# Attention unit: the transposition of the maxima ahead of the next unit's scores, with reordered VectorE and GpSimd steps and a second buffer

## The diff under test

On TensorE the transposition of the maxima is issued ahead of the next unit's scores. On VectorE the two steps of negation are issued ahead of the second and third steps of weighting. On GpSimd the subtraction is issued ahead of the addition. The buffer between weighting and addition exists twice, one for each half of the heads, and the weighting waits for the addition of two units back in place of the last one.

```diff
--- before.py
+++ after.py
@@ -610,7 +610,7 @@
         rec = beside(2 * 2 * HH, F32).rearrange("p (u n) -> p u n", u=2)
         ob = beside(2 * E, F32).rearrange("p (j n) -> p j n", j=2)
         oT = beside(2 * EC * P, F16).rearrange("p (s c n) -> p s c n", s=2, c=EC)
-        otmp = beside(2 * HH * D, F32)
+        otmp = [beside(2 * HH * D, F32) for _ in range(2)]
         S0, ST0, PO, OT, MI = 0, 2, 4, 6, 7
         (ld_s0, ld_s1, ld_s2, ld_s3, ld_v0, ld_v1, zeroed, qk_zeroed, sel_set, sel_done, scores, max_done, negm_done, m_T, m_copied, scoresT,
          exp_done, p_hi, p_split, pv_done, normed, o_T, o_hi, o_split, o_proj, x1_done, dchain, weighed) = sems(
@@ -709,17 +709,17 @@
 
                 def body(un):
                     pr, done = un.next(-1), un.next(-3)
+                    if pr.exists():
+                        pool.wait_ge(p_hi, pr.u + 1)
+                        nc.gpsimd.tensor_tensor(ph[:, pr.h, 1], prob[pr.h], ph[:, pr.h, 0], ALU.subtract)\
+                            .then_inc(p_split, 1)
                     if done.exists():
                         pool.wait_ge(weighed, done.u + 1)
                         if done.o >= 4:
                             pool.wait_ge(o_T, done.b - 1)
-                        t = otmp.rearrange("p (h k d) -> p h k d", h=HH, k=2)
+                        t = otmp[done.h].rearrange("p (h k d) -> p h k d", h=HH, k=2)
                         o = ob[:, done.j, done.h * HH * D:(done.h + 1) * HH * D].rearrange("p (h d) -> p h d", d=D)
                         nc.gpsimd.tensor_tensor(o, t[:, :, 0, :], t[:, :, 1, :], ALU.add).then_inc(normed, 1)
-                    if pr.exists():
-                        pool.wait_ge(p_hi, pr.u + 1)
-                        nc.gpsimd.tensor_tensor(ph[:, pr.h, 1], prob[pr.h], ph[:, pr.h, 0], ALU.subtract)\
-                            .then_inc(p_split, 1)
 
                 units(pool, body)
 
@@ -733,7 +733,7 @@
                     u, h = un.u, un.h
                     po = psb[PO + h][:, 0:HH * 2 * VW].rearrange("p (h k v) -> p h k v", h=HH, k=2)
                     r = rec[:, h, :].rearrange("p (h k) -> p h k", k=2)
-                    t = otmp.rearrange("p (h k d) -> p h k d", h=HH, k=2)
+                    t = otmp[h].rearrange("p (h k d) -> p h k d", h=HH, k=2)
                     if step == 0:
                         dve.wait_ge(pv_done, u + 1)
                         nc.vector.reciprocal(r, po[:, :, :, D]).then_inc(dchain, 1)
@@ -743,8 +743,8 @@
                             .then_inc(dchain, 1)
                     else:
                         dve.wait_ge(dchain, u * 2 + 2)
-                        if un.o >= 1:
-                            dve.wait_ge(normed, u)
+                        if un.o >= 2:
+                            dve.wait_ge(normed, u - 1)
                         nc.vector.tensor_tensor(t, po[:, :, :, 0:D], r.unsqueeze(3).broadcast_to([P, HH, 2, D]),
                                                 ALU.mult).then_inc(weighed, 1)
 
@@ -764,8 +764,6 @@
                         norm(done, 0)
                     if nx.exists():
                         maximum(nx, 1)
-                    if done.exists():
-                        norm(done, 1)
                     if nx.exists():
                         u, h = nx.u, nx.h
                         dve.wait_ge(max_done, u * 2 + 2)
@@ -774,12 +772,14 @@
                         nc.vector.tensor_scalar(negm[:, h, 0:2 * HH], mxu[:, h, :], -1.0 / MSC, None, ALU.mult)\
                             .then_inc(negm_done, 1)
                     if done.exists():
-                        norm(done, 2)
+                        norm(done, 1)
                     if nx.exists():
                         dve.wait_ge(negm_done, u * 2 + 1)
                         nc.vector.scalar_tensor_tensor(negm[:, h, 2 * HH:4 * HH], mxu[:, h, :], -1.0 / MSC,
                                                        negm[:, h, 0:2 * HH], ALU.mult, ALU.subtract)\
                             .then_inc(negm_done, 1)
+                    if done.exists():
+                        norm(done, 2)
                     x_of, ob_of = un.next(-8), un.next(-6)
                     if un.h == 0 and x_of.exists():
                         dve.wait_ge(o_proj, x_of.b + 1)
@@ -837,6 +837,13 @@
 
                 def body(un):
                     nx, done = un.next(1), un.next(-2)
+                    if un.exists():
+                        u, h = un.u, un.h
+                        pe.wait_ge(negm_done, u * 2 + 2)
+                        if un.o >= 1:
+                            pe.wait_ge(m_copied, u)
+                        nc.tensor.transpose(psb[MI][0:4 * HH, 0:P // 2].bitcast(F16), negm[:, h, :], identh[:, :])\
+                            .then_inc(m_T, 1)
                     if nx.exists():
                         pe.wait_ge(ld_s[nx.r], nx.turn * 48 + 48)
                         for hd in range(HH):
@@ -850,12 +857,6 @@
                                 last.then_inc(scores, 1)
                     if un.exists():
                         u, h = un.u, un.h
-                        pe.wait_ge(negm_done, u * 2 + 2)
-                        if un.o >= 1:
-                            pe.wait_ge(m_copied, u)
-                        nc.tensor.transpose(psb[MI][0:4 * HH, 0:P // 2].bitcast(F16), negm[:, h, :], identh[:, :])\
-                            .then_inc(m_T, 1)
-                    if un.exists():
                         pe.wait_ge(m_copied, u + 1)
                         for hd in range(HH):
                             head = h * HH + hd
```

## The computation

```python
def _L0_xattn_ref(query, key, value, Wq, Wk, Wv, Wo):
    qb, kb, vb = proj_blocks(query, Wq), proj_blocks(key, Wk), proj_blocks(value, Wv)
    qg, kg, vg = qb[:, :, rows], kb[:, :, cols], vb[:, :, cols]
    scores = jnp.einsum('bhpqd,bhpkd->bhpqk', qg, kg) * scale
    attn = jax.nn.softmax(scores, axis=-1)
    ob = jnp.einsum('bhpqk,bhpkd->bhpqd', attn, vg)
    acc = jax.ops.segment_sum(ob.transpose(2, 0, 1, 3, 4), rows, num_segments=nb)
    ...
    return out @ Wo.T

x = x + _L0_xattn_ref(_layernorm(x), ctx_1024, ctx_1024, Wq, Wk, Wv, Wo)
x = x + _L0_ffn_ref(_layernorm(x), gate_w, w1, w2)   # 8 experts, top 2
```

## Baseline

| | |
|---|---|
| time, median of 3 | 958.09 us (956.62 to 959.13) |
| profiled execution | 956.64 us, span 954.9 us |
| TensorE busy over the span | 721.1 us (76%) |
| VectorE, ScalarE, GpSimd busy | 639.7, 467.4, 358.1 us |
| granted TensorE clock, 172 to 361 us | 1.00 |
| busy in the 27 us from 226 us: TensorE, VectorE, ScalarE, GpSimd | 23.10, 20.76, 20.95, 20.18 us |
| exponential L811, mean of 128 | 758 ns |
| subtraction L721, mean of 64 | 2126 ns |
| from the copy L823 at 238.29 us to the weighting matmuls L879 at 239.74 us | 1.45 us |

### Its profile

How to read it: one execution, slowest core, us unless ns; L and a number is a source line. 1 busy time by engine, 2 the same in 40 slices (tenths; PEclk the granted TensorE clock), 3 DMA queues, 4 the chain that set the end, 5 groups by cost and what they waited for, 6 DMA issues and landing times. The chain is left out here.

```text
span 954.9 us, 26833 instructions
## 1 busy us (share of the span) xinstructions
PE 721.1 (76%) x9768; PEld 620.1 (65%) x9769; DVE 639.7 (67%) x1645; ACT 467.4 (49%) x720; POOL 358.1 (38%) x324
## 2 busy tenths in 40 slices
PE   1388764788888887442359999999999999999920
PEld 1255533677777776342149898989898989898920
DVE  5489985878787878677956565656565656454547
ACT  0577752777777777352234444444444444333300
POOL 0222202777777777240023333333333333333210
PEclk7599996999999999555569999999999999999975
DMA  9668873333333331122467511111111111111049
GB/s 301 227 221 299 299 246 96 84 79 80 77 80 76 80 77 42 45 89 79 143 207 269 173 44 44 44 40 46 38 49 42 44 39 45 40 48 43 25 164 363
DMA packets 124576, 108.00 MB, mean 113 GB/s; under 512 B 57741, under 2 KB 112015, under 8 KB 124528
## 3 DMA queue, kind: packets, MB, share of 16 engines
q1 hardware_dynamic: 117712, 89.68, 30.3%
q0 software_dynamic: 6816, 17.71, 5.9%
HBM read 77.73 MB, written 30.54 MB: 113 GB/s over the span
## 5 line engine op out<-in xcount | busy, mean ns | idle before, releaser
L1457 ACT ACTIVATE phase_region<-bank,zero,s_pre 128x512 f32<-128x512 f32 x142 | 110.4, 777 | 224.7 <-PE bank L1391 224.7
L1391 PE MATMUL bank<-phase_region,expert_weights 128*128 128x128 f16 x3408 | 205.4, 220 | 1.9 <-ACT phase_region L1449 1.9
L1413 PE MATMUL bank<-expert_weights,phase_region 128*128 x1704 | 205.4, 279 | 0.2
L1391 PEld LDWEIGHTS bank<-phase_region,expert_weights 128*128 x3408 | 199.2, 98 | 4.3 <-issue 2.4
L1413 PEld LDWEIGHTS bank<-expert_weights,phase_region 128*128 128x128 f16 x1704 | 167.0, 100 | 23.3 <-issue 0.8
L1343 POOL DMA_INDIRECT expert_out<-beside_region,attn_weights x71 | 71.9, 1013 | 269.7 <-DVE beside_region L1468 258.2
L721 POOL TENSOR_TENSOR phase_region<-phase_region 128x1024 f16<-128x1024 f32 x64 | 136.0, 2126 | 8.2 <-ACT phase_region L830 7.2
L1482 DVE TENSOR_SCALAR phase_region<-phase_region,s_hid 128x512 f16<-128x512 f32 x142 | 69.1, 487 | 91.5 <-ACT phase_region L1457 91.2
L753 DVE TENSOR_REDUCE beside_region<-bank 128x8 f32<-128x512 f32 x128 | 83.9, 658 | 48.1 <-PE bank L847 48.1
L1484 DVE SCALAR_TENSOR_TENSOR phase_region<-phase_region,s_hid 128x512 f16<-128x512 f32 x142 | 106.7, 751 | 5.1
L811 ACT ACTIVATE phase_region<-bank,pbias,s_attn 128x512 f32<-128x512 f32 x128 | 96.9, 758 | 0.3 <-POOL phase_region L721 0.3
(11 more groups left out here) (181 smaller groups left out, 1041.2 us busy)
## 6 DMA issues: line engine op xcount, KB each, us to landing
expert_weights<-in_L_ffn_w_dram SPq DMA_DIRECT2D x32, 1024.0 KB, 6.2
qk_split<-beside_region SPq DMA_DIRECT2D x64, 128.0 KB
phase_region<-qk_split SPq DMA_DIRECT2D x64, 128.0 KB, 2.4
expert_weights<-expert_out SPq DMA_DIRECT2D x8, 1024.0 KB, 13.1
v_split<-beside_region SPq DMA_DIRECT2D x8, 544.0 KB, 4.4
beside_region<-v_split SPq DMA_DIRECT2D x64, 68.0 KB, 2.3
expert_weights<-in_ctx_dram SPq DMA_DIRECT2D x4, 1024.0 KB, 10.5
residual<-in_x_dram SPq DMA_DIRECT2D x4, 1024.0 KB, 11.8
```

The source lines that it names most:

```text
L1391: last = nc.tensor.matmul(psb[tile.par * NQ + q][:, (f % SQ) * SLOTS:(f % SQ + 1) * SLOTS], w1_tile(e, a, c, f), xT[:, tile.par, 2 * s + c ...
L1413: last = nc.tensor.matmul(psb[4 + tile.par][:, 0:E], hid[:, tile.par, s, f, :], w2_tile(e, a, f), start=(n == 0), stop=(n == len(OUTPUT_TE ...
L1457: nc.scalar.activation(gel[:, q], psb[tile.par * NQ + q][:, :], ACT.Gelu, bias=zero1[:, :], scale=s_pre[:, :]).then_inc(gel_done, 1)
```

## Measured

Run time went up by 2.1%.

| | before | after |
|---|---|---|
| time, median | 957.94 us (956.62 to 959.13) | 977.59 us (976.73 to 979.13) |
| ratio | | 1.0207, 95% interval 1.0188 to 1.0226 |
| span of the profiled execution | 954.9 us | 975.0 us |
| VectorE busy | 639.7 us | 690.1 us |
| copies L823, first to last | 161.31 to 373.8 us | 162.9 to 395.81 us |

The kernel became 2% slower. The loss lies in the attention: (7.44 - 6.81) x 32 pairs is 20.2 us, and the medians differ by 19.65 us. VectorE, whose instructions are the same in number and shape, is busy for 50.4 us more. One of the eleven executions of the control further down (the kernel before with its small operands moved) ran at a granted clock of 0.705, lower than all others, and took 1081.6 us, so it is compared with none.

What follows compares the result with a forecast made beforehand. Bound: a TensorE-ScalarE ring in program order. Gaps save 0.77 us a pair, about 0.6 after a 0.15 wait; some 29 pairs take 17 to 18 us off 958.1, giving 941 us, range 935 to 949.

Steps and rivals of the forecast that it cites:

- That TensorE reached the transposition too late, and that 0.54 us of scores stood in its way: Steady attention: TensorE transposes the maxima only behind the next unit's eight score matmuls, 0.54 us, twice per pair.
- The gain of 0.77 us a pair less 0.15 us for a later wait: Steady attention: both gaps together shorten by 0.77 us; weighting matmuls then wait about 0.15, leaving about 0.6 a pair.
- The short gap was to fall to 2.71 us: Shorter copy-to-copy gap, from 2.94 us: ScalarE becomes the limit with 0.96, 0.96, 0.76 and some 0.03 to issue.
- The long gap was to fall from 3.84 to 3.30 us: Longer copy-to-copy gap of a pair: the full 0.54 us of scores goes.
- a wait of 0.15: Weighting matmuls, starting 1.45 us behind a copy, wait about 0.15 us for GpSimd's subtraction, ending 4.2 after the earlier copy.
- That an instruction takes what it took before: Attention sums use durations from the earlier profile, such as subtraction 2.12 us, cast 1.06, exponential 0.76; no lengthening was forecast.
- VectorE's new order brings the negated maxima 0.4 us sooner: VectorE in attention: negated maxima come 0.4 us sooner, needed because TensorE now blocks on them before issuing scores.
- keeps that wait small: GpSimd's new order starts one subtraction a pair 0.3 us sooner, keeping the weighting matmuls' wait of about 0.15 small.
- The way to a slower kernel that the prediction named: TensorE's block ends last in both gaps; scores, maxima, negation ring with VectorE: pair 7.0 us, 965 in all.
- The chance of 0.04 for a slower kernel: Whole kernel: chance 0.04 of being slower by over 0.3%, against 0.93 for faster by over 0.3%.

## Review

### Why the prediction was wrong

The main cause of the slowdown: in the changed kernel the first part of VectorE's negation of the maxima, a 128x16 instruction of 0.18 us, starts inside GpSimd's 2.13 us subtraction once in each of the last 27 pairs of units (a pair is one batch, 32 in all) and doesn't end until the subtraction does, up to 1.90 us later. TensorE's transposition, and ScalarE's copy of its result, wait for it. With only the maxima and reciprocals moved to PSUM, every order and wait left as changed, the negations started as far inside the subtractions (0.27 to 0.49 us behind their start), none took more than 0.18 us, and the kernel took 943.6 us in place of 977.6; the same move in the kernel before brought 956.5 against 958.2. The mean pair, from copy to copy, took 6.81 us in the kernel before, 7.44 in the changed one and 6.33 with the operands in PSUM.

Point by point:

- **That TensorE reached the transposition too late, and that 0.54 us of scores stood in its way: right.** In the changed kernel the short one of a pair's two gaps between copies fell from 2.94 to 2.59 us. With the negation no longer held, a pair took 6.33 us against 6.81 before.
- **The gain of 0.77 us a pair less 0.15 us for a later wait: the right order of size for the scheduling alone, but too large, and wrong gap by gap.** It gave about 0.6 us a pair and 941 us; without held instructions the pair gained 0.48 us and the kernel took 943.6, of which the move to PSUM by itself may be 1.7 us (956.5 against 958.2). The short gap was to fall to 2.71 us and fell to 2.59, as the copy started 0.10 us before the recorded end of the exponential ahead of it (303.59 and 303.69 us). The long gap was to fall from 3.84 to 3.30 us, or 3.45 with the wait, and fell only to 3.74. The weighting matmuls began 1.78 us behind the copy (305.37 and 303.59 us), where the sum had 1.45 and a wait of 0.15: they waited for the subtraction, so that what the short gap gained beyond the forecast the long one lost.
- **That an instruction takes what it took before: this is the step that failed.** The prediction took the negation at its old duration, and said that GpSimd's earlier subtraction keeps a wait small and that VectorE's new order brings the negated maxima 0.4 us sooner. It never asked what runs on GpSimd at the moment of the negation. In the long gap of the changed kernel the second negated part was done 2.14 us behind the last maxima (309.18 and 311.32 us), where the kernel before had 0.71 (307.74 and 308.45 us) and the changed kernel with its operands in PSUM 0.41. In the kernel before, GpSimd's addition stood ahead of its subtraction and waited for VectorE's weighting, and each subtraction began almost 1 us after the first negated part was done: at 305.71 and 308.94 us, against 304.75 and 307.96. With this old order of GpSimd alone put back into the changed kernel, the first part took 0.17 to 0.22 us in the steady part, so there the order acts as an interlock nobody had named. In the old rhythm it wasn't needed: GpSimd's new order alone took 954.4 us. The whole change removed the interlock and shifted the rhythm. As the timeline has it, VectorE works off 1.3 us of residual and casts once a pair (306.60 to 307.86 us), the next maxima start right behind at 307.79 us, and the negation behind them falls into a subtraction that has just started, 0.26 to 0.49 us before.
- **Why the hold costs 1.11 us a pair (7.44 against 6.33 us) and not the full 1.7:** VectorE had slack. With the operands in PSUM it ended the second part at 306.32 us and the transposition came only at 306.98.
- **GpSimd's new order "keeps that wait small": right, and undervalued.** With GpSimd's old order and everything else changed, the kernel took 972.1 us, with the negation at its short time in the steady part: subtraction, weighting matmuls, transposition, scores, maxima, VectorE's weighting, addition and the next subtraction closed a ring, a chain of waits that comes back to its start, of 7.2 us a pair. With the operands in PSUM as well it was still 966.9 us. With GpSimd's and VectorE's old orders and TensorE's new one it was 964.1 us. So TensorE's new order gains only with GpSimd's new order, and the two together only with a negation that isn't held.
- **The way to a slower kernel that the prediction named was the right place with the wrong mechanism.** It had TensorE blocked ahead of the scores by VectorE's negation, a pair of 7.0 us and 965 us in all; measured were 7.44 and 977.6 us. TensorE does wait there, 1.03 us a pair. But the ring of scores, maxima and negation doesn't bind by itself, as the 943.6 us show; the negation has to be stretched. The chance of 0.04 for a slower kernel was low for a change that made TensorE wait for another engine earlier than before.

The trace of the kernel before held a warning: its scaling of the reciprocal (L742) had a median of 201 ns and a longest of 1907, and at the end of its attention the timeline had that instruction at 1.23 and 1.91 us, for 16 numbers a partition. The timelines of GpSimd and VectorE in the kernel before show it ending with the subtraction (378.55 and 378.58 us):

```profile
376.42 2.13 POOL L721 TENSOR_TENSOR phase_region<-phase_region 128x1024 f16<-128x1024 f32 x1
376.67 1.91 DVE L742 TENSOR_TENSOR beside_region<-beside_region,wcoef 128x16 f32<-128x16 f32 x1
378.61 0.42 DVE L748 TENSOR_TENSOR beside_region<-bank,beside_region 128x256 f32<-128x256 f32 x1
```

The traces of this case fit what the Trainium skill states in "SBUF — State Buffer", section "Who interferes with whom": VectorE and GpSimd share a pair of SBUF ports as an exclusive lock, taken by `tensor_scalar` in its two-port mode, and for reads by instructions with two SBUF inputs, and the one that comes second is blocked in full. Here the second was held until 311.07 to 311.10 us, the end of the subtraction. "VectorE: DVE Perf Modes" of the Trainium skill, section "Why PSUM operands drop a tier", says that an operand in PSUM rules the two-port mode out; here such a negation ran in 0.17 us inside a subtraction. That the held negation runs in the two-port mode, no run here shows by itself.

### What to carry to other kernels

When two engines are reordered, lay their instructions over each other in time and ask which pairs now run together that didn't before; a small VectorE instruction with all its inputs in SBUF, like the negation and the scaling here, has to be counted at up to 2 us beside a GpSimd instruction of 2 us. Look at the longest of a tiny instruction and not at its mean or median, since one of 1.9 us among many of 0.2 points to the collision ahead of the change. A wait that looks useless may be what keeps two engines apart, and putting the small operands in PSUM freed this kernel from needing it.

### What the runs showed of the hardware that wasn't expected

- A VectorE instruction on 128x16 numbers took 1.89 us inside a GpSimd subtraction with operands in SBUF, and 0.17 us inside one with its input in PSUM. The time is shown as busy, not as idle with a releaser, and no wait for GpSimd is listed before it.
- The first part has one input, from SBUF. Instructions with two SBUF inputs were held too: the second part up to 2110 ns, the scaling of the reciprocal up to 1907 ns in the kernel before. With one of the inputs in PSUM their longest were 175 and 176 ns, in a kernel where both ran inside subtractions.
- The subtraction itself didn't suffer: 2126 ns in the mean before, 2129 after.
- Even in the steady part of the kernel before, the scaling of the reciprocal often ended with a subtraction: it started some 1.9 us into it and took 0.20 to 0.29 us, where its shortest was 0.152.
- Not tried: which of the three moved operand reads is needed, whether TensorE's or VectorE's new order is what moves the negation into the subtraction, and whether a negation that starts first would hold the subtraction.
